# An audio-tower attention kernel: TensorE takes two steps at a time, ScalarE issues the skewed loads, VectorE adds half of the residual

**Profiler page.** How to read it: one execution, slowest core, us unless ns; L and a number is a source line. 1 busy time by engine, 2 the same in 40 slices (tenths; PEclk the granted TensorE clock), 3 DMA queues, 4 the chain that set the end, 5 groups by cost and what they waited for, 6 DMA issues and landing times.

```text
span 338.6 us, 5728 instructions; the slowest of 8 cores (334.9 to 338.6 us)
## 1 busy us (share of the span) xinstructions
PE 304.6 (90%) x1803; PEld 232.6 (69%) x1803; DVE 224.6 (66%) x595; ACT 171.5 (51%) x482; POOL 151.4 (45%) x138
## 2 busy tenths in 40 slices
PE   1699999999999999378888999998999999999980
PEld 1587788788888888343765777776777776766770
DVE  0496998493976002397574688777888888875655
ACT  3215470403030002369449778887788877544562
POOL 1458405494990000340643675449443954444310
PEclk9999999999999999759796799999999999999996
DMA  7955023504010000001586877997999888974013
GB/s 179 236 156 179 0 70 126 194 24 171 16 54 27 3 0 2 2 1 43 182 251 168 261 217 236 292 292 238 256 292 300 261 255 255 245 201 122 1 39 85
DMA packets 43659, 50.16 MB, mean 148 GB/s; under 512 B 3767, under 2 KB 42006, under 8 KB 42702
## 3 DMA queue, kind: packets, MB, share of 16 engines
q1 hardware_dynamic: 43106, 49.55, 49.2%
q10 hardware_dynamic: 524, 0.25, 0.3%
HBM read 27.76 MB, written 18.86 MB: 138 GB/s over the span
## 4 chain that ended last, share of the span: by engine, by line
PE 34%; DMA 10%; DVE 4%; issue 1%; ACT 1%; SPq 0%; DVEq 0%; ACTq 0%
PE o_p L1212 14%; PE e_p L1194 8%; DMA scratch_scores<-raw_sb 7%; PE s_p L1165 5%; DMA bd<-scratch_scores 3%; PE raw_p L1149 3%; PE o_p L1181 1%; PE raw_p L1231 1%; PE raw_p L1224 1%; PE raw_p L1131 1%; DVE q_stack L1408 1%; ACT e_sb L1280 1%; DVE y L1365 1%; DVE stats L1370 0%; DVE v_sb L1403 0%
## 5 line engine op out<-in xcount | busy, mean ns | idle before, releaser
L1111 POOL TENSOR_TENSOR e_sb<-e_sb,inverse 128x504 f32<-128x504 f32 x64 | 65.7, 1028 | 69.1 <-DVE inverse L1337 67.3
L388 PE MATMUL gram_p<-x_parts 128*128 128x512 f32 x336 | 83.2, 356 | 0.0
L1280 ACT ACTIVATE e_sb<-x_neg,neg_max 128x252 f32<-128x252 f32 x128 | 63.6, 500 | 27.5 <-DVE neg_max L1348 25.6
L1212 PE MATMUL o_p<-e_t,v_sb 128*32 128x128 f32 x512 | 68.3, 277 | 3.4 <-DVE y L1362 1.8
L388 PEld LDWEIGHTS gram_p<-x_parts 128*128 128x128 f32 x336 | 62.9, 188 | 10.9 <-issue 0.9
L1212 PEld LDWEIGHTS o_p<-e_t,v_sb 128*32 128x32 f32 x512 | 51.3, 110 | 14.7 <-issue 8.3
L317 POOL TENSOR_TENSOR x_raw<-x_raw,m_rows 128x3200 f32<-128x3200 f32 (+2 forms) x6 | 40.7, 6776 | 43.4 <-DMA x_raw<-in_x_rest 32.6
L1348 DVE CUSTOM_DVE_ANT_0 x_neg<-s_p,bd 128x252 f32<-128x252 f32 x128 | 48.2, 414 | 14.9 <-DMA bd<-scratch_scores 9.9
L391 PE MATMUL gram_p<-x_parts 128*128 128x512 f32 x112 | 44.3, 395 | 0.0
L997 DVE COPY e_t<-e_p 128x512 f32<-128x512 f32 x56 | 38.3, 685 | 7.5 <-PE o_p L1212 5.4
L1194 PE MATMUL e_p<-ident,e_sb 128*128 128x128 f32 x256 | 42.7, 291 | 0.0
(11 more groups left out here) (185 smaller groups left out, 356.2 us busy)
## 6 DMA issues: line engine op xcount, KB each, us to landing
scratch_scores<-raw_sb SPq DMA_DIRECT2D x32, 544.0 KB, 7.6
bd<-scratch_scores SPq DMA_DIRECT2D x32, 504.0 KB, 5.7
x_raw<-in_x_rest SPq DMA_DIRECT2D x4, 1600.0 KB, 8.0
q_stack<-parts SPq DMA_DIRECT2D x18, 128.0 KB, 6.2
x_raw<-in_x_rest SPq DMA_DIRECT2D x1, 1536.0 KB, 10.7
x_in<-in_x_own SPq DMA_DIRECT2D x2, 512.0 KB, 7.8
x_raw<-in_x_rest SPq DMA_DIRECT2D x1, 768.0 KB, 7.8
p_stack<-pos_parts SPq DMA_DIRECT2D x24, 32.0 KB, 1.8
```

The source lines that it names most:

```text
L388: nc.tensor.matmul(gram_p[bank][:, 0:2 * lags * s.D], high, data[:, t + lag:t + lag + lags, :, :].rearrange("p t a c -> p (t a c)"), start ...
L1111: nc.gpsimd.tensor_tensor(data, data, inverse[:, n % E_SLOTS, :].unsqueeze(2).to_broadcast([s.TT, 2, s.T]), ALU.mult).then_inc(normed, 1)
L1212: last = nc.tensor.matmul(o_p[rows, place:place + s.TT], v_sb[:, b, j, head // 2, cols], e_t[:, n % 2, c:c + s.TT], start=(j == 0), stop=( ...
L1280: nc.scalar.activation(e_sb[:, n % E_SLOTS, a, 0:s.T], x_neg[:, n % 2, a, :], ACT.Exp, scale=-1.0, bias=neg_max[:, n % 2, a:a + 1], accum_ ...
```

**Starting point.**

| what | value |
|---|---|
| time, median of 3 | 340.27 us (339.77 to 340.31) |
| profiled execution, its own time | 340.35 us |
| its span on the slowest core | 338.6 us (8 cores: 334.9 to 338.6) |
| PE busy | 304.6 us, 90% of the span |
| PEld (weight loads) busy | 232.6 us, 69% |
| DVE (VectorE) busy | 224.6 us, 66% |
| ACT (ScalarE) busy | 171.5 us, 51% |
| POOL (GpSimd) busy | 151.4 us, 45% |
| DMA moved | 50.16 MB, mean 148 GB/s |

**Task.**

```python
def _L0_attn_ref(x, ...):                       # x = layernorm(h), 8 heads of 16
    ...
    matrix_bd = jnp.matmul(q_v, p.transpose(0, 1, 3, 2))
    matrix_bd = rel_shift(matrix_bd)[:, :, :, :T] * scale      # T = 252
    scores = jnp.matmul(q_u, k.transpose(0, 1, 3, 2)) * scale + matrix_bd
    attn = jax.nn.softmax(scores.astype(jnp.float32), axis=-1).astype(x.dtype)
    out = jnp.matmul(attn, v)
    out = out.transpose(0, 2, 1, 3).reshape(B, T, Hh * d)
    return out @ Wo + bo

h = _L0_tok_ref(x, ...)
h = h + _L0_attn_ref(_layernorm(h, axis=-1), ...)
h = h + _L0_ffn_ref(_layernorm(h, axis=-1), ...)               # last term: here its layernorm
return h
```

**Modification.** TensorE's loop goes in pairs of steps: the scores of two steps, then the turning of two, then the values of two. `e_sb` has 5 slots instead of 3, and `e_t` has 4 slots instead of 2, in the memory of `xn_t`, which isn't read any more by then. The skewed loads of `bd` are issued by ScalarE on its own DMA queue instead of by SyncE, two halves ahead, behind the exponentials. For the first two of the four quarters the residual matmul is left out; VectorE adds the residual to the projection into `h_tiles`, from which the statistics and the output of these quarters are then read. The order of the last steps and of VectorE's loop is adapted.

```diff
@@ -877,17 +877,19 @@
     RAW_SLOTS = 6
     RAW_BANKS = 3
     BUFFERS = 4
-    E_SLOTS = 3
+    E_SLOTS = 5
+    T_SLOTS = 4
     QUARTERS = 4
     LAST = QUARTERS - 1
     WIDE = 4 * s.TT
     DVE_COPIES = N - s.B
     EW = s.TP
     VALUES_AFTER = range(HALF - 1, FIRST - 4, 4)
-    RESIDUAL_BESIDE = (N - 10, N - 8, N - 6)
+    RESIDUAL_BESIDE = (N - 8,)
+    ADDED_LATE = 2
     LAST_ADDED = (N // 2 - 5, N // 2 - 4, N // 2 - 1, N // 2)
     MOMENTS_BESIDE = (N - 3, N - 1)
-    PROJECT_BESIDE = (N - 5, N - 3, N + 3)
+    PROJECT_BESIDE = (N - 5, N - 3)
     KEYS_OF = (PARTS, s.T - PARTS)
     OUT_ROWS = (((0, s.TT),), ((0, 112), (112, s.T - s.TT)))
     with ExitStack() as ctx:
@@ -899,7 +901,7 @@
         e_sb = sb("e_sb", [s.TT, E_SLOTS, 2, EW])
         e_sum = sb("e_sum", [s.TT, E_SLOTS, 2])
         inverse = sb("inverse", [s.TT, E_SLOTS, 2])
-        e_t = sb("e_t", [PARTS, 2, 2 * s.TP])
+        e_t = xn_t[:, 0:T_SLOTS, :]
         warm = sb("warm", [PARTS, 1])
         bias_rows = sb("bias_rows", [PARTS, 1])
         stats = sb("stats4", [s.TT, s.BLOCKS, 6])
@@ -942,6 +944,7 @@
         o_ready = sem("o_ready")
         o_copied = sem("o_copied")
         attention_ready = sem("attention_ready")
+        h_summed = sem("h_summed")
         r_ready = sem("r_ready")
         stats_done = sem("stats_done4")
         moments_done = sem("moments_done4")
@@ -977,6 +980,11 @@
                                  h_tiles[first:end, a, batches, :])\
                   .then_inc(out_stored, 16)
 
+        def result(f, i):
+
+            a, batches = quarter(f)
+            return h_tiles[:, a, batches.start + i, :] if f < ADDED_LATE else a_p[f][0:s.TT, s.D * i:s.D * (i + 1)]
+
         def by_dve(groups):
             return (min(groups, FIRST) + 1) // 3
 
@@ -993,8 +1001,8 @@
 
         def copy_weights(op, engine, n, done):
             engine.wait_ge(e_turned, n + 1)
-            wait(engine, o_ready, n - 1)
-            op(e_t[:, n % 2, :], e_p[n % 2][:, :]).then_inc(done, 1)
+            wait(engine, o_ready, n - T_SLOTS + 1)
+            op(e_t[:, n % T_SLOTS, :], e_p[n % 2][:, :]).then_inc(done, 1)
 
         def bank(job):
             if job in early:
@@ -1046,19 +1054,6 @@
                                   [[s.PITCH, s.WROWS], [s.group_step(), s.CHUNK], [1, s.STORED]]),
                              raw_sb[:, c % RAW_SLOTS, :, :]).then_inc(raw_stored[c % RAW_SLOTS], 16)
 
-            def load_bd(half, part):
-                head, a = half_of(half)
-                for c in range(CHUNKS * half, CHUNKS * (half + 1)):
-                    sp.wait_ge(raw_stored[c % RAW_SLOTS], 16 * (c // RAW_SLOTS + 1))
-
-                wait(sp, s_summed, 2 * HALF_STEPS * (half - 3))
-                query = s.B * s.PITCH - 1
-                first, end = s.B // 2 * part, s.B // 2 * (part + 1)
-                sp.dma_start(bd[:, half % BUFFERS, first:end, :],
-                             dram(scratch, head * scratch.shape[1] + s.TT * a * query + s.WIN - 1 + first * s.PITCH,
-                                  [[query, s.TT], [s.PITCH, s.B // 2], [1, s.T]]))\
-                  .then_inc(bd_loaded[half % BUFFERS][part], 16)
-
             def load_queries(head):
                 wait(sp, raw_ready, 2 * s.GROUPS * (head // 2 - Q_SLOTS + 1))
                 wait(sp, q_turned, s.PAIRS * (head // 2 - Q_SLOTS + 1))
@@ -1068,15 +1063,10 @@
             for c in range(CHUNKS * HALVES):
                 store_raw(c)
                 half, late = divmod(c, CHUNKS)
-                if half >= 1 and late == 0:
-                    load_bd(half - 1, 0)
-                    load_bd(half - 1, 1)
-                elif half >= 1:
+                if late:
                     pair, rest = divmod(half, 4)
                     if pair and rest in (1, 2) and 2 * pair + rest + 1 < s.H:
                         load_queries(2 * pair + rest + 1)
-            load_bd(HALVES - 1, 0)
-            load_bd(HALVES - 1, 1)
             for f, done, count in ((0, out_by_dve, 4), (1, out_by_act, 4), (LAST, out_by_dve, 8)):
                 sp.wait_ge(done, count)
                 store_output(sp, f)
@@ -1210,7 +1200,7 @@
                     for j in range(2):
                         c = s.TP * j + s.TT * i
                         last = nc.tensor.matmul(o_p[rows, place:place + s.TT], v_sb[:, b, j, head // 2, cols],
-                                                e_t[:, n % 2, c:c + s.TT], start=(j == 0), stop=(j == 1))
+                                                e_t[:, n % T_SLOTS, c:c + s.TT], start=(j == 0), stop=(j == 1))
                 last.then_inc(o_ready, 1)
 
             def residual(f):
@@ -1226,10 +1216,12 @@
 
             def project(f):
                 pe.wait_ge(o_copied, LAST_ADDED[f])
+                if f < ADDED_LATE:
+                    wait_copied(pe, ALL_GROUPS)
                 a, batches = quarter(f)
                 for i in range(4):
                     last = nc.tensor.matmul(a_p[f][0:s.TT, s.D * i:s.D * (i + 1)], o_tiles[:, a, batches.start + i, :],
-                                            wo_sb[:, :], start=False, stop=True, skip_group_check=True)
+                                            wo_sb[:, :], start=(f < ADDED_LATE), stop=True, skip_group_check=True)
                 last.then_inc(attention_ready, 1)
 
             for kind, number in early:
@@ -1240,20 +1232,30 @@
             pe.wait_ge(keys_copied, 4)
             pe.wait_ge(queries_copied, 4)
             scores(0)
-            for n in range(N + 4):
-                if n + 1 < N:
-                    scores(n + 1)
-                if 2 <= n < N + 2:
+            scores(1)
+            for n in range(0, N, 2):
+                if n + 2 < N:
+                    scores(n + 2)
+                    scores(n + 3)
+                if n >= 2:
                     turn_weights(n - 2)
-                if 4 <= n < N + 4:
+                    turn_weights(n - 1)
+                if n >= 4:
                     values(n - 4)
+                    values(n - 3)
 
                 if n in RESIDUAL_BESIDE:
-                    residual(RESIDUAL_BESIDE.index(n))
-                if n == N - 1:
-                    residual(LAST)
-                if n in PROJECT_BESIDE:
-                    project(PROJECT_BESIDE.index(n))
+                    residual(ADDED_LATE + RESIDUAL_BESIDE.index(n))
+                if n + 1 in PROJECT_BESIDE:
+                    project(PROJECT_BESIDE.index(n + 1))
+            turn_weights(N - 2)
+            values(N - 4)
+            turn_weights(N - 1)
+            values(N - 3)
+            residual(LAST)
+            values(N - 2)
+            values(N - 1)
+            project(LAST - 1)
             project(LAST)
 
         @block.scalar
@@ -1266,6 +1268,20 @@
                 nc.scalar.activation(raw_sb[:, c % RAW_SLOTS, q % s.CHUNK, :], bank((RAW, q))[0:s.WROWS, 0:s.STORED], ACT.Copy)\
                   .then_inc(raw_by_act, 1)
 
+            def load_bd(half):
+                head, a = half_of(half)
+                for c in range(CHUNKS * half, CHUNKS * (half + 1)):
+                    act.wait_ge(raw_stored[c % RAW_SLOTS], 16 * (c // RAW_SLOTS + 1))
+
+                wait(act, s_summed, 2 * HALF_STEPS * (half - 3))
+                query = s.B * s.PITCH - 1
+                for part in range(2):
+                    first, end = s.B // 2 * part, s.B // 2 * (part + 1)
+                    act.dma_start(bd[:, half % BUFFERS, first:end, :],
+                                 dram(scratch, head * scratch.shape[1] + s.TT * a * query + s.WIN - 1 + first * s.PITCH,
+                                      [[query, s.TT], [s.PITCH, s.B // 2], [1, s.T]]))\
+                      .then_inc(bd_loaded[half % BUFFERS][part], 16)
+
             def copy_keys(k):
                 pair, x = divmod(k, 4)
                 act.wait_ge(keys_ready, k + 1)
@@ -1286,15 +1302,23 @@
                     copy_keys(number)
                 if kind == RAW and number % 3 != 1:
                     copy_raw(number)
-            for n in range(N):
-
-                for q in raw_groups(n):
-                    copy_raw(q)
-                if key_tile(n) is not None:
-                    copy_keys(key_tile(n))
-                if n - 3 >= DVE_COPIES:
-                    copy_weights(nc.scalar.copy, act, n - 3, e_copied_by_act)
-                exps(n)
+                if (kind, number) == (RAW, 2 * HALF - 1):
+                    load_bd(0)
+            for first in range(0, N, 2):
+                for n in (first, first + 1):
+                    for q in raw_groups(n):
+                        copy_raw(q)
+                    if key_tile(n) is not None:
+                        copy_keys(key_tile(n))
+                for n in (first, first + 1):
+                    if n - 4 >= DVE_COPIES:
+                        copy_weights(nc.scalar.copy, act, n - 4, e_copied_by_act)
+                    exps(n)
+                if first == 0:
```

(55 more changed lines are left out.)

**Estimate beforehand.** The prediction took TensorE to set the steps' pace, with nearly full DMA engines and VectorE limiting the gain. It summed 340.3 - 7 (steps) - 2 (residual) + 1.5 (end) to about 332.5 us, range 324 to 342 us.

**Effect.** Run time went up by 0.74%.

The changed kernel takes 342.77 us (median of 8 runs, 339.87 to 344.07) against 339.94 us before on the same chip: ratio 1.0074, 95% interval 1.0038 to 1.0109. It is 0.7% slower. The ratio leaves out the two of the eight executions after that ran in the chip's slower state, though the median counts them. The profiled execution took 343.04 us; its slowest core spans 341.3 us (338.6 before), the others 334.6 to 338.4 us.

What follows compares the result with a forecast made beforehand.

Steps and rivals of the forecast that it cites:

- what was said of it: TensorE's scores, turnings and values, 180 to 320 us: pairing steps halves group starts, so up to 20 of 40.3 us idle could go.
- 7 us from the steps: Steady attention steps: of about 14 us over 125 us that the DMA share allows, half is kept, 7 us less.
- the neighbours are nearly full: From 230 to 260 us VectorE is busy 24.35 of 30 us and DMA 0.89 of the time, so little gain stays.
- A DMA share of 0.89: From 230 to 260 us: with DMA traffic unchanged, a stretch can shrink by at most 11%.
- The residual, 2 us less on TensorE: Two residual matmuls leave TensorE, 1.05 us each in the chain of waits: 2 us less.
- The end, 1.5 us more: Kernel's end: a pipeline deeper by two steps drains and VectorE adds two quarters, about 1.5 us more.
- The way to the other side: Loads late in most halves, ScalarE held at stores: 0.5 us lost in each of 16 halves, 348 us; slower given 0.26.

**Why the prediction was wrong.**

The prediction was 332.5 us, faster (its terms as written add up to 332.8); the kernel took 342.77 us against 339.94 us before, ratio 1.0074 (1.0038 to 1.0109), slower.

**The main cause: four raw score matmuls per pair, three banks.** The fourth raw score matmul of each pair waits until ScalarE has copied the first out of its bank of PSUM, and TensorE, which works in order, waits with it: 0.54 us a pair, all that grouping gains. Taking two steps at a time did to TensorE what was said of it: idle time ahead of TensorE's groups of scores, turnings and values fell from 40.3 to 23.7 us on the profiled core. In the same trace the idle time ahead of the raw score matmuls rose from 3.2 to 15.7 us, 14.2 us of it ended by ScalarE's copy of a bank. In some steps TensorE also puts together a tile of the keys for later heads; a pair of steps without one took 4.05 us before, takes TensorE 3.55 us where no raw scores are left, and 4.09 us where they are: grouping gives 0.50 us, and the fourth raw matmul takes 0.54 us. One step at a time, its two matmuls mostly found a free bank (1.7 us of such waits in all), because ScalarE copied between the steps. When the third and fourth matmul were let into the same bank, with the scores of one group in four lost and all other work kept, TensorE's pair fell to 3.58 us, steps 16 to 52 from 77.8 to 72.2 us, and the kernel took 334.62 us (0.9858 of the time before). Moving the fourth matmul behind a turning of weights, which halves the waits for a copy (14.2 to 7.4 us) but lets it run alone, left the pair at 4.02 us and the kernel at 342.27 us. What it needs is a bank and a score matmul to run beside.

**The step that failed.** The prediction counted on 7 us from the steps, half of what it thought the DMA engines leave, "because the neighbours are nearly full". The steady steps gained nothing (steps 16 to 52: 77.4 us before, 77.8 us after), and it wasn't the neighbours: with the two matmuls in one bank the same DMA traffic and the same work of VectorE ran in a stretch that was 7% shorter. The term that is missing is the wait of the fourth raw matmul for a bank, 0.54 us a pair. The prediction counted engines and not buffers. The diff doubles the slots of the turned weights and adds slots for the exponentials, but leaves the raw banks at three, while the number of raw matmuls that are issued together goes from two to four.

**The size of that term, and its reason.** With the wait out of the way, steps 0 to 52 took 104.5 us, against 112.2 us before: 7.7 us, close to the 7 us. But that the size fits is in part luck. A DMA share of 0.89 was taken for a wall; the kernel before already showed 1.00 from 210 to 230 us, and with the two matmuls in one bank it was 1.01 to 1.07 on the slowest core. The next limit is the other neighbour, VectorE. From step 24 on it takes 3.76 us for a pair, with raw scores and without, where TensorE takes 3.55 to 3.58 us. So of the 0.50 us by which grouping shortens TensorE's pair the kernel can keep only 4.05 - 3.76 = 0.29 us.

**The residual, 2 us less on TensorE.** The two matmuls left TensorE, but VectorE sets the pace of steps 52 to 60 by then (3.77 us a pair), so these steps are only 0.9 us shorter, and half of that comes back in the additions at the end: with the residual put back on TensorE steps 52 to 60 took 0.9 us more and the end 0.5 us less, and the kernel 342.75 us. The term was 2 us and measured 0.5 us on a core, nothing in the whole time.

**The end, 1.5 us more.** Its sign was right, its size and its reason were not. From step 60 to the end it takes 31.0 us instead of 27.9, 3.1 us more. The reason given was a deeper pipeline that drains and the additions on VectorE. In the trace VectorE waits 1.63 and 1.34 us for a projection, works 2.0 us on an addition and its statistics, and only then copies the values for which TensorE stands 1.23 and 2.05 us. With these statistics later in VectorE's order, and nothing else changed, this stretch took 28.2 us and the kernel 339.07 us (0.9957 of the time before). So this order is enough to turn the change as a whole from slightly slower into slightly faster. Of the 3.1 us it leaves 0.3 us for the drain and the additions together.

**The start, not in the sum.** Steps 0 to 16 take 35.8 us in the mean instead of 34.8, and 38.4 us on the worst core. The load for steps 4 and 5 is issued 2 us later on the profiled core, behind ScalarE's first exponentials, and lands after 9.36 us while SyncE's stores run beside it. TensorE, busy 0.47 and 0.54 us in two windows of 2 us, stands, and on three cores its granted clock then stays at 0.50 for longer (to about 199 us on the profiled core, where before it was 0.98 and more from 190 us on); one later pair takes 6.4 to 6.9 us there instead of 4.56. These three cores have the long starts, 37.4 to 38.4 us. With the loads on SyncE again the first 16 steps took 34.9 us, and the kernel 340.99 us. The Trainium skill says in "DMA: Bandwidth & Descriptors", section "Issuing engines are not separate DMA queues", that transfers started by different engines run on the same 16 DMA engines and interleave. The trace agrees as far as the loads go: on the profiled core the median load takes 6.6 us to land instead of 5.7, the longest 12.1 instead of 8.6. The median store, no longer in one queue with them, takes 5.0 us instead of 7.6.

**The way to the other side.** Late loads and a held ScalarE were to bring 348 us. The late load came, but once, at the start, and not in most halves. VectorE's waits for loads fell from 9.9 to 4.6 us on the profiled core. Over the 8 cores they hardly changed, 21.0 and 21.9 us in sum: before, two cores waited all along the steps, and after, seven cores wait at the start alone. ScalarE's queue helps the later loads: in pairs of steps but with the loads on SyncE three cores waited 4.9 to 16.4 us for them. ScalarE was held up once on one core in the run with two matmuls in one bank, by the issue of a load and not by a store, for about 1.3 us. The rise came in another way than the one foreseen.

**Why slower and not equal.** The mean of the cores' spans rose only from 337.0 to 337.3 us: -3.8 us in the eight steps without raw scores, and the start, the steady steps and the end add 1.1, 0.4 and 3.1 us; 0.5 us went ahead of step 0. The time is that of the slowest core, 341.3 us instead of 338.6 in the profiled executions, and that core is the one with the longest first 16 steps, at the lower clock. How far this scatter of the start, rather than the mean, makes the 2.8 us of the median was not settled: there is one profile of each kernel.

**What to carry to other kernels.**

Before steps are grouped, count every ring of buffers against the number of producers that will be issued together, not only the rings that the diff widens: one bank too few put an in-order engine to sleep in each pair and ate the whole gain. Then look for the engine that is next: here VectorE, at 3.76 us a pair, takes back 0.2 of the 0.5 us. A small matmul that runs beside another costs nothing only there; moved elsewhere it is a group with a start of its own. And in an in-order engine at the end of a loop, work that nobody waits for yet (statistics) belongs behind the copy that frees the next matmul's bank: moving it was worth 2.8 us here. A transfer that comes late at the start can cost more than its own wait, where TensorE stands and the granted clock stays low behind it.

**What the runs showed of the hardware that was not expected.**

A raw score matmul of 64 rows, started within 0.01 us of a score matmul on the other 64 rows, added next to nothing: with all four beside a score, TensorE's pair took 3.58 us, against 3.55 us without any. Alone between two groups, the same matmul took 0.32 us and lengthened the turnings around it from 1.02 to 2 x 0.59 us. The Trainium skill describes in "TensorE: Matmul & The Clock Gate", section "Part 3: Packing small matmuls — row/col tiling", that matmuls on different row groups of the array run at the same time; the trace agrees, with 3.58 and 3.55 us.

A DMA share of 0.9 of the time was not a wall: with shorter pairs the engines of the slowest core showed 1.01 to 1.07 from 200 to 260 us and moved 289 to 315 GB/s, against 0.90 to 0.95 and 272 to 281 GB/s in the changed kernel. The share goes over 1 with one queue too: 1.08 on the kernel before from 186 to 188 us.
